# Loading the first expert's slot rows ahead of the second half of the second expert's weights

### What does this kernel compute?

```python
x = x + attention(layernorm(x), w_qkv, w_proj)
x = x + wkv(16, 128, 512, w, u, layernorm(x), ctx)
x = x + ffn(layernorm(x), Wg, W1, W2, W3)
...
def ffn(x, Wg, W1, W2, W3):        # E = 8 experts, hidden size 352
    topk_s, topk_i = top_k(x @ Wg.T, 2)
    probs = softmax(topk_s)
    w = scatter(probs, topk_i)     # [..., E], zero for experts not picked
    y = 0
    for e in range(E):
        h = silu(x @ W1[e].T) * (x @ W2[e].T)
        y = y + w[..., e:e+1] * (h @ W3[e].T)
    return y
```

### Which lines change?

SyncE issues the load of expert 0's slot rows between the two halves of expert 1's weights, not after both. VectorE gets a wait for `tab_set`, a semaphore that it raises itself at the end of `slot_table()`, before it enters the loop over slots.

```diff
             x2_to_out(15)
             x3_to_rows(15)
             load_second(0)
+            slot_rows_in(0)
             load_second(1)
-            slot_rows_in(0)
             for e in range(1, E):
                 slot_rows_in(e)
             for e in range(2, E):
@@ -1723,6 +1723,7 @@
             rest_of(dve, 1, 2)
             rest_of(dve, 1, 3)
             main_h()
+            dve.wait_ge(s["tab_set"], 1)
             slots(dve, moe)
```

### What did one profiled run look like?

How to read it: one execution, slowest core, us unless ns; L and a number is a source line. 1 busy time by engine, 2 the same in 40 slices (tenths; PEclk the granted TensorE clock), 3 DMA queues, 4 the chain that set the end, 5 groups by cost and what they waited for, 6 DMA issues and landing times.

```text
span 665.9 us, 15276 instructions
## 1 busy us (share of the span) xinstructions
PE 601.7 (90%) x4551; PEld 507.5 (76%) x4552; DVE 452.9 (68%) x948; ACT 375.7 (56%) x858; POOL 287.1 (43%) x274
## 2 busy tenths in 40 slices
PE   3999999999999999999979872899999999999980
PEld 2777788777877778777766532799999999999970
DVE  4676889999899999989997983254444444535330
ACT  4666778787788877887787852142424242424210
POOL 1222233330354413444763453165656574838331
PEclk9999999999999999999988975999999999999996
DMA  8700010111101131111332145565656574744432
GB/s 323 277 2 1 33 64 33 64 50 50 64 33 49 50 131 57 40 49 50 110 102 79 49 120 129 174 150 138 150 142 148 144 204 87 196 95 79 79 50 30
DMA packets 26767, 64.50 MB, mean 97 GB/s; under 512 B 5328, under 2 KB 5328, under 8 KB 24656
## 3 DMA queue, kind: packets, MB, share of 16 engines
q1 hardware_dynamic: 17328, 44.19, 19.3%
q0 software_dynamic: 9392, 19.70, 16.0%
HBM read 45.24 MB, written 18.78 MB: 96 GB/s over the span
## 4 chain that ended last, share of the span: by engine, by line
PE 81%; issue 6%; DMA 5%; DVE 3%; POOL 2%; ACT 2%; POOLq 0%; SPq 0%; DVEq 0%; ACTq 0%
PE qk_ps L542 11%; PE qk_ps L543 11%; PE qk_ps L544 11%; PE t L548 7%; PE att L629 4%; PE vp L542 4%; PE vp L544 4%; PE vp L543 4%; PE att L542 3%; PE att L543 3%; PE att L544 3%; PE att L634 3%; PE att L621 3%; PE qk_ps L548 2%; PE att L640 2%
## 5 line engine op out<-in xcount | busy, mean ns | idle before, releaser
L542 PE MATMUL qk_ps<-wbig,xnT_hi 128*128 (+2 forms) x400 | 146.9, 367 | 11.1 <-issue 5.0
L543 PE MATMUL qk_ps<-wbig,xnT_hi 128*128 (+2 forms) x400 | 140.2, 350 | 0.0
L544 PE MATMUL qk_ps<-wbig,xnT_lo 128*128 (+2 forms) x400 | 140.1, 350 | 0.0
L542 PEld LDWEIGHTS qk_ps<-wbig,xnT_hi 128*128 128x128 f32 x400 | 76.7, 192 | 18.9 <-issue 14.8
L544 PEld LDWEIGHTS qk_ps<-wbig,xnT_lo 128*128 128x128 f32 x400 | 76.7, 192 | 5.9
L543 PEld LDWEIGHTS qk_ps<-wbig,xnT_hi 128*128 128x128 f32 x400 | 76.9, 192 | 4.1
L261 POOL TENSOR_TENSOR yT<-num,rden 128x512 f32<-128x512 f32 x16 | 21.1, 1319 | 126.1 <-issue 112.4
L913 ACT ACTIVATE scratch<-att,nb 128x128 f32<-128x128 f32 x256 | 73.7, 394 | 2.7 <-DVE nb L1304 2.7
L1118 ACT ACTIVATE kA<-qk_ps 128x352 f32<-128x352 f32 x34 | 15.8, 464 | 92.1 <-PE qk_ps L544 92.1
L1625 DVE TENSOR_TENSOR qT<-qk_ps,kA 128x352 f32<-128x352 f32 x34 | 17.9, 525 | 71.5 <-ACT kA L1118 71.5
L369 POOL DMA_INDIRECT y_out<-o_sb,ids_out x34 | 54.7, 1608 | 5.7 <-issue 5.1
(11 more groups left out here) (198 smaller groups left out, 1501.1 us busy)
## 6 DMA issues: line engine op xcount, KB each, us to landing
wraw<-w_moe SPq DMA_DIRECT2D x16, 1088.0 KB, 5.5
vT<-ctxT SPq DMA_DIRECT2D x16, 256.0 KB, 2.7
ctx_rows<-ctx SPq DMA_DIRECT2D x16, 256.0 KB, 3.0
y_out<-xres SPq DMA_DIRECT2D x16, 256.0 KB, 2.1
x3n_rows<-x3n SPq DMA_DIRECT2D x16, 256.0 KB, 2.0
xres<-x SPq DMA_DIRECT2D x2, 1536.0 KB, 13.9
scratch<-w_qkv SPq DMA_DIRECT2D x4, 512.0 KB, 7.4
scratch<-w_qkv SPq DMA_DIRECT2D x1, 1024.0 KB, 10.9
```

The costliest lines, as they stand in the source:

```text
L542: pe.matmul(dst, hi[:, k, :], w_hi, start=first, stop=False)
L543: pe.matmul(dst, hi[:, k, :], w_lo, start=False, stop=False)
L544: return pe.matmul(dst, lo[:, k, :], w_hi, start=False, stop=last)
```

### What were the times without the change?

| | |
|---|---|
| median of 3 runs | 664.96 us |
| the profiled execution's own time | 667.64 us |
| its span in the profile | 665.9 us |
| TensorE matmul busy | 601.7 us, 90% |
| VectorE busy | 452.9 us, 68% |
| ScalarE busy | 375.7 us, 56% |
| GpSimd busy | 287.1 us, 43% |

### Faster or slower?

The kernel now needs 1.1% less time.

The kernel after takes 658.36 us (median of 4 runs, 657.41 to 663.06), the kernel before 665.32 us in the same comparison (4 runs, 662.93 to 668.65). The ratio is 0.9889 with a 95% interval of 0.9853 to 0.9925: by the ratio 7.4 us faster, the interval reaching from 5.0 to 9.8 us (the two medians are 7.0 us apart). The direction and the range of the prediction held, the latter by 0.6 us (its lower end was 657.8); its point (661.0 us) was 2.6 us too high, and the gain of 1.1% had been given a chance of 0.13.

A forecast was written before the change was run, and what follows sets the result against it. TensorE waits for the main loop's first slot, whose rows come behind weights; after that TensorE is the limit. The sum was 664.96 - 3.3 (first gather's end) - 0.7 (loop gather) = 661.0 us, range 657.8 to 664.4.

The forecast's parts named there:

- "Behind them" in the queue: Before the main loop, SyncE issues slot rows at 398.39, behind weights issued at 397.96; VectorE copies ids only at 405.05.
- The landing: Rows issued near 398.3 land some 2.9 us later, so ids come at about 401.3 instead of 405.05: 3.8 us gained.
- The first gather: Main loop's first slot: gather starts near 402.2 beside weights and output scatter, ends at 406.3 instead of 409.65: 3.3 us gained.
- The loop's first gathers: Third-loop gather, 7.20 us beside third expert's weights with TensorE idle 1.44 us, would start ahead of them: perhaps 0.7 us.
- The clock: At TensorE's wait before the main loop: a shorter idle stretch may spare part of the low clock, up to 2 us.
- The rival: Moved gather shares DMA engines with weights, takes 7.2 us, lands at 409.4; kernel stays at 665 us; no separate chance given.

### Why was the prediction right, and where its sum was too small?

**The main cause.** The small load of the first expert's slot rows (26 values a partition) came 0.43 us behind 1,088 KB of weights and took until they were through: 6.66 us from its issue to the use of the ids, with TensorE idle. In the trace before, by the profile's record of every DMA packet, the weights' packets ran from 399.14 to 404.44 us and the rows' only from 403.69 to 404.53 us. Put ahead of the weights the load lands after 1.6 us, and the ids are copied 1.6 to 1.8 us after its issue. With the two loads issued in the same half microsecond as before, only their order exchanged, the kernel takes 659.05 us, ratio 0.9868 (0.9821 to 0.9914); the whole change is 0.9889 (0.9853 to 0.9925). That is what the prediction named as the source, and it is shown. Its size has a rest that is not explained: the old order with only the added VectorE wait came to 0.9975 (0.9955 to 0.9995). A part of the 6.66 us may also be the output scatter's, which no run isolates: before, its packets moved beside the weights throughout (398.84 to 404.12 us), and the weights' packets took 5.3 us; with the weights held until the first gather had landed, a scatter moved beside them for 0.8 us and they took 3.4 us.

**"Behind them" in the queue.** The prediction said that the rows stood behind the weights on SyncE's queue and left open whether the queue or the traffic holds them. It is not the queue: issued from ScalarE's queue 0.41 us after the weights, the rows took 6.91 us and the kernel gained nothing beyond the old order with only the VectorE wait added (0.9977 against 0.9975). The Trainium skill, DMA: Bandwidth & Descriptors, section Issuing engines are not separate DMA queues, says that DMAs of all issuing engines run on the same 16 DMA engines; the 6.91 us agree. Its section Queues, rings and completion order says that a DMA engine takes its queues in turn, a packet at a time, and that a packet is typically 9 to 17 descriptors. The trace has the half as 128 pieces of 8,704 bytes, on average 8 for each of 16 engines; if each is one descriptor, an engine's whole share can be one packet, and the small load has to wait for it. The first of the rows' packets (104 bytes each) started 4.18 us after the issue, as the weights neared their end, which fits; what it was that held them is not shown.

**The landing: mis-sized.** The prediction took 2.9 us for a row load with nothing ahead, from the spacing of five issues. That spacing also holds SyncE's wait and the reading of the start index; the load lands after 1.6 us, and the way from issue to ids is 1.82 us. It also put the issue near 398.3 us; the rows can go 2.14 us after the start of the last table entry, which would have been 397.5 in the trace before. The two together are worth 5.7 us and not 3.8. More is not to be had from the load: VectorE copied the ids right behind its own work on the slot table, 3.96 us after the last table entry, also where the rows were issued 0.25 us later.

**The first gather: right in kind, too small in size.** It was predicted to end 4.1 us after its start because the weights and an output scatter still move; it took 5.49 us. With the weights held until it had landed it took 3.66 us. What this takes back is 1.8 us. Net, the first main product starts 3.9 us earlier after the last table entry; 3.3 had been predicted. That the two are close is in part luck: the landing was priced 1.9 us too low and the slower gather 1.4 us too low, and the two errors go against each other. The scatter that ScalarE waits for was not in the way: ScalarE went on at 399.51 us, before the gather landed at 403.67.

**The loop's first gathers: the term that failed most.** The prediction expected the first gather of the loop to start a little ahead of the third expert's weights and gave it 0.7 us, half of a 1.44 us wait. Its reason was right: from the last table entry on, the weights' issue moved forward by 2.4 us, as predicted, and the gather by 4.8 us, so it starts 2.57 us ahead of them. The stall went altogether, with a smaller one at the gather after it: 8.32 and 6.98 us from one gather to the next became 6.72 and 6.72, 1.9 us. In the trace before this stall was even mild. In the old order with only the VectorE wait added the two steps were 8.84 and 8.53 us, with the weights issued 0.8 us ahead of the gather. So the old order loses 1.9 to 3.9 us there in these two traces, and the new one nothing.

**The clock: named, not priced.** The idle stretch of TensorE ahead of the transposes was 11.85 us and is 7.01 us. The granted clock is at half speed (1.2 of 2.4 GHz) at the first products in both kernels (0.50 and 0.52 granted): 0.29 us each and not 0.16. It lasted from 412.48 to 417.5 us before and from 406.50 to 409.7 us after, worth 0.9 us. The prediction had "up to 2 us" outside its sum. The amount is not fixed: with the weights held until the first gather had landed, the idle wait was shorter still (5.14 us) and half speed lasted 6.2 us of products, which gave back most of the 1.8 us that this kernel had gained. There the clock had fallen ahead of that wait: 0.65 was granted from 385 to 394 us, with TensorE busy 81% of the time, and 0.50 through the wait.

**The rival.** The strongest way to no gain was that the moved gather would take 7.2 us again. It took 5.49, and even 7.2 us would have left 2.2 us of the 5.7.

**The sum.** Predicted 3.3 + 0.7 = 4.0 us; the two traces give 5.7 - 1.8 + 0.9 + 1.9 = 6.7 us, the times 7.4 us (5.0 to 9.8). The order of the rows and their landing were read rightly; the size of the landing, the second stall and the clock were each put too low.

### What carries over to other kernels?

A small load on which a waiting engine depends belongs ahead of a large one in time, and another issuing engine's queue did not replace that here; the large one, issued 0.39 us behind, cost it nothing, as its first packet came only after the small load was through. Look also at what the shift does to later meetings: a gather that starts 1.3 us or more ahead of a 2 x 1,088 KB load ran into no wait here, one that starts from 0.2 us ahead of it to 0.8 us behind it took 7.2 us and more, and one 3.4 us behind it still took 6.08 us. To price a load, take its way from issue to first use and not the spacing of issues that wait for each other.

### What did the runs show of the hardware?

- A load of 26 values a partition, issued 0.4 us behind 1,088 KB, took 6.7 to 7.1 us on the same queue and 6.91 us on another engine's queue; issued 0.39 us ahead of the same 1,088 KB it took 1.57 us, its packets being through 1.5 us before the first of the 1,088 KB moved. With 544 KB ahead and 544 KB behind it was 4.95 us.
- A gather of 128 rows of 2 KB took 3.66 us with no weights in flight, 5.49 us started 1.4 us behind 1,088 KB, 4.74 us started 2.1 us behind it, and 7.2 to 8.0 us with 2 x 1,088 KB issued from 0.8 us ahead of it to 0.2 us behind it.
- How long the first products ran at half speed did not follow the length of the idle stretch ahead of them: 5.0 us with 11.85 us idle, 3.2 us with 7.01 us, 6.2 us with 5.14 us. In the last of these the granted clock had fallen before the idle stretch began (0.65 from 385 to 394 us, 0.50 from 394.0 to 399.3 us).
- By their packet records (128 packets of 8,704 bytes), 1,088 KB moved in 3.3 to 3.4 us with an output scatter beside them for 0.7 to 0.8 us, and in 5.3 us with one beside them almost throughout.
- A row load of 16.0 KB issued 1.55 us behind 1,088 KB landed after 4.8 us, and one issued with no weights moving after 1.7 us.
- Where an execution stood when the change acts differed by up to 4.5 us between traces with the same instructions ahead of it (last table entry at 390.9 to 395.4 us in kernels that have the weights ahead of the rows).
